# A new order for the first 15 microseconds of an attention and mixture-of-experts kernel

## What was changed

The query and key half of the weights has a load and a semaphore of its own, ahead of the value and projection half. Two small loads are waited for separately, and two loads move from ScalarE's queue to SyncE's. TensorE first runs 22 matmuls on a tile of ones, and 6 more in two other places. ScalarE runs a Copy of one column early. The low part of x of batch 0 is made on VectorE and no longer on GpSimd. The product of the value and projection weights comes after the first projection. VectorE's preparations are cut into two functions that run in step 0 and step 1, behind the row maxima.

```diff
-                sp.dma_start(w_raw[:].rearrange("p n d -> p (n d)"), w_attn).then_inc(w_loaded, 16)
+                sp.dma_start(w_raw[:, 0:2].rearrange("p n d -> p (n d)"), w_attn[:, 0:2 * D]).then_inc(qk_loaded, 16)
                 load_xt(0, 0)
                 load_xt(1, 1)
+                sp.dma_start(w_raw[:, 2:4].rearrange("p n d -> p (n d)"), w_attn[:, 2 * D:4 * D])\
+                    .then_inc(vp_loaded, 16)
                 load_x(0, 0)
+                sp.dma_start(tok_t[:], tokens).then_inc(tok_loaded, 16)
                 sp.dma_start(res_raw[:], res_w).then_inc(res_w_loaded, 16)
+                sp.dma_start(res_out[:], res_out_w.rearrange("(c p) d -> p c d", p=P)).then_inc(res_loaded, 16)
...
-                pe.wait_ge(w_loaded, 16 * W_DMAS)
+                def keep_busy(n):
+                    for _ in range(n):
+                        pe.matmul(psum[7][:, 0:P], ones_b[:], ones_b[:], start=True, stop=True)
+
+                pe.wait_ge(prep, 1)
+                keep_busy(22)
+                pe.wait_ge(qk_loaded, 16)
                 pe.matmul(psum[0][:, 0:D], w_raw[:, 0], w_raw[:, 1], start=True, stop=True).then_inc(prep_mm, 1)
+                pe.wait_ge(vecs_loaded, 16 * V_DMAS)
                 pe.matmul(psum[1][:, 0:1], w_raw[:, 1], b_q, start=True, stop=True).then_inc(prep_mm, 1)
-                pe.matmul(psum[2][:, 0:D], w_raw[:, 2], w_raw[:, 3], start=True, stop=True).then_inc(prep_mm, 1)
-                pe.wait_ge(prep, 2)
-                pe.wait_ge(prep_g, 4)
-                pe.matmul(psum[3][:, 0:D], bv_b[:], w_raw[:, 3], start=True, stop=False)
-                pe.matmul(psum[3][:, 0:D], ones_row[0:1, :], bproj_row[:], start=False, stop=True).then_inc(prep_mm, 1)
+                keep_busy(6)
...
+                pe.wait_ge(prep, 4)
+                pe.wait_ge(xtH_ready, 1)
+                pe.matmul(psum[0][:], aH[:], xtH[:, 0], start=True, stop=False)
                 pe.wait_ge(prep, 5)
-                project(0, 0)
-                pe.wait_ge(prep, 10)
-                pe.wait_ge(consts_loaded, 16)
+                pe.matmul(psum[0][:], aL[:], xtH[:, 0], start=False, stop=False)
+                pe.wait_ge(xtL_ready, 1)
+                pe.matmul(psum[0][:], aH[:], xtL[:, 0], start=False, stop=True).then_inc(z_done, 1)
+                pe.wait_ge(vp_loaded, 16)
+                pe.matmul(psum[4][:, 0:D], w_raw[:, 2], w_raw[:, 3], start=True, stop=True).then_inc(prep_mm, 1)
+                pe.wait_ge(prep, 2)
+                pe.wait_ge(prep_g, 4)
+                pe.matmul(psum[5][:, 0:D], bv_b[:], w_raw[:, 3], start=True, stop=False)
+                pe.matmul(psum[5][:, 0:D], ones_row[0:1, :], bproj_row[:], start=False, stop=True).then_inc(prep_mm, 1)
+                keep_busy(6)
...
-                act.dma_start(vecs[:], small).then_inc(w_loaded, 16)
-                act.dma_start(bproj_row[:], b_proj.rearrange("(a d) -> a d", a=1)).then_inc(w_loaded, 16)
-                act.dma_start(cst[:], consts).then_inc(consts_loaded, 16)
-                act.dma_start(tok_t[:], tokens).then_inc(tok_loaded, 16)
-                act.dma_start(res_out[:], res_out_w.rearrange("(c p) d -> p c d", p=P)).then_inc(res_loaded, 16)
+                act.dma_start(vecs[:], small).then_inc(vecs_loaded, 16)
+                act.dma_start(bproj_row[:], b_proj.rearrange("(a d) -> a d", a=1)).then_inc(vecs_loaded, 16)
+                act.wait_ge(prep, 1)
+                act.activation(table_in[:], ones_b[:, 0:1], ACT.Copy).then_inc(table_set, 1)
...
                 x_high(0, 0)
+                act.dma_start(cst[:], consts).then_inc(consts_loaded, 16)
+                x_high(1, 1)
                 act.wait_ge(prep, 6)
                 z_high(0, 0)
-                x_high(1, 1)
...
-                ve.wait_ge(prep_mm, 4)
+                ve.wait_ge(xtH_ready, 1)
+                ve.tensor_tensor(xtL[:, 0], xt_in[:, 0], xtH[:, 0].bitcast(F32), ALU.subtract).then_inc(xtL_ready, 1)
+                ve.wait_ge(prep_mm, 2)
                 ve.tensor_scalar(c_z[:], psum[1][:, 0:1], scale, None, ALU.mult).then_inc(prep, 1)
...
                 z_low(0, 0)
+                ve.wait_ge(prep_mm, 4)
+                ve.tensor_copy(w_vp[:], psum[4][:, 0:D]).then_inc(prep, 1)
+                ve.tensor_copy(b_vp[:], psum[5][:, 0:D]).then_inc(prep, 1)
+
+                def split_weights():
+                    ve.wait_ge(consts_loaded, 16)
+                    ve.tensor_copy(ident_b[:], ident).then_inc(prep, 1)
+                    ve.tensor_copy(upper_b[:], cst[:, P:2 * P]).then_inc(prep, 1)
+                    ve.memset(tsum[:, 0], 0.0).then_inc(prep_w, 1)
+                    ve.wait_ge(prep_w, 1)
+                    ve.wait_ge(res_w_loaded, 32)
+                    ve.tensor_copy(resH[:], res_raw[:]).then_inc(prep_w, 1)
+                    ve.wait_ge(prep_w, 2)
+                    ve.tensor_tensor(resL[:], res_raw[:], resH[:].bitcast(F32), ALU.subtract).then_inc(prep_w, 1)
...
                     if real(i - 3):
                         gate_sums(i - 3, v)
                         slots_and_coefs(i - 3, v)
+                    if i == 0:
+                        split_weights()
+                    if i == 1:
+                        pair_bias()
                     if real(i + 1):
                         z_low(i + 1, v)
...
-                x_low(0, 0)
+                po.wait_ge(xtL_ready, 1)
                 x_low(1, 1)
```

More of the change, by code:

```diff
@@ L241, in attention @@
             slo = sb("slo", [P, 2, J])
-            w_loaded = sem("w_loaded")
+            qk_loaded = sem("qk_loaded")
+            vp_loaded = sem("vp_loaded")
+            vecs_loaded = sem("vecs_loaded")
+            table_set = sem("table_set")
+            table_in = sb("table_in", [P, 1])
             emptied = sem("emptied")
@@ L292, in attention @@
             CS = 6
-            W_DMAS = 3
+            V_DMAS = 2
             def real(b):
@@ L446, in step @@
                         project(i + 1, v)
+                    if i == 0:
+                        pe.wait_ge(prep, 8)
+                        pe.wait_ge(consts_loaded, 16)
+                    if i == 3:
+                        pe.wait_ge(prep, 10)
                     if real(i - 3):
@@ new lines, in pair_bias @@
+                def pair_bias():
+                    ve.tensor_copy(bias_hi[:], bias_raw[:]).then_inc(prep_w, 1)
+                    ve.wait_ge(prep_w, 4)
+                    ve.tensor_tensor(bias_lo[:], bias_raw[:], bias_hi[:].bitcast(F32), ALU.subtract)\
+                        .then_inc(prep_w, 1)
+                    ve.wait_ge(prep_w, 5)
+                    ve.tensor_scalar(bias_lo[:], bias_lo[:], cst[0:2, 1:2], None, ALU.mult).then_inc(prep_w, 1)
+                    ve.wait_ge(prep_w, 6)
+                    ve.scalar_tensor_tensor(bias_sum[:], bias_hi[:].bitcast(F32), cst[0:2, 0:1], bias_lo[:],
+                                            ALU.mult, ALU.add).then_inc(prep_w, 1)
+                    ve.wait_ge(prep_w, 7)
+                    ve.wait_ge(zero_set, 1)
+                    ve.tensor_copy(bias_pair[:].rearrange("p j d -> p (j d)"), zero_t[:]).then_inc(prep_w, 1)
+                    ve.tensor_copy(ones_pair[:], zero_t[:, 0:P]).then_inc(prep_w, 1)
+                    ve.wait_ge(prep_w, 9)
+                    ve.tensor_copy(bias_pair[0:2], bias_sum[:].rearrange("p (a d) -> p a d", a=1)
+                                   .broadcast_to([2, J, D])).then_inc(prep_w, 1)
+                    ve.tensor_copy(ones_pair[0:2], ones_row[:]).then_inc(prep_w, 1)
@@ L835, in gpsimd @@
                 po.memset(expo[:, 2 * J:3 * J], -0.5).then_inc(prep_g, 1)
-                po.wait_ge(w_loaded, 16 * W_DMAS)
+                po.wait_ge(vecs_loaded, 16 * V_DMAS)
                 po.tensor_copy(bv_b[:], b_v.broadcast_to([P, P])).then_inc(prep_g, 1)
```

## What the kernel has to compute

```python
qkv = einsum('bsd,de->bse', x, w_qkv) + b_qkv
q, k, v = split(qkv, 3)
attn = softmax(q @ k.T / sqrt(128))
x = layernorm(x + (attn @ v) @ w_proj + b_proj)        # first layer norm
a = layer_norm(x, attn_nw, attn_nb)
gates = softmax(a @ wg); idx = argmax(gates)           # capacity: S / 8 tokens per expert
moe = gate * expert_mlp[idx](a)
res = gelu(a @ res_inter_w + res_inter_b) @ res_output_w + res_output_b
coef = softmax(a @ res_coef)
ffn = res * coef[0] + moe * coef[1] + x                 # x: input of this part
out = layernorm(x + ffn)
```

## Where the time went without the edit

| | before |
|---|---|
| median of 3 runs | 437.84 us (436.46 to 438.17) |
| profiled execution, its own time | 436.64 us |
| its span | 434.5 us |
| TensorE matmul busy | 402.9 us, 93% |
| VectorE busy | 324.6 us, 75% |
| ScalarE busy | 302.0 us, 70% |
| GpSimd busy | 289.3 us, 67% |

### One profiled run, no edit

How to read it: one execution, slowest core, us unless ns; L and a number is a source line. 1 busy time by engine, 2 the same in 40 slices (tenths; PEclk the granted TensorE clock), 3 DMA queues, 4 the chain that set the end, 5 groups by cost and what they waited for, 6 DMA issues and landing times. The chain is left out here.

```text
span 434.5 us, 8178 instructions
## 1 busy us (share of the span) xinstructions
PE 402.9 (93%) x2365; PEld 321.8 (74%) x2365; DVE 324.6 (75%) x1141; ACT 302.0 (70%) x614; POOL 289.3 (67%) x300
## 2 busy tenths in 40 slices
PE   4699999999999999988999999999999999999950
PEld 3567767777777777765887888888877899999950
DVE  4655777778887777776418999999993688988760
ACT  2467777887777777777657788788776967657620
POOL 3415578887777777775550476666667479999864
PEclk9999999999999999999999999999999999999985
DMA  5645133444111111400023242333111232343201
GB/s 188 248 147 176 48 112 136 141 158 155 64 62 55 55 32 31 127 6 8 8 58 121 81 107 86 90 110 101 54 37 38 82 95 97 111 135 97 87 36 48
DMA packets 26514, 39.42 MB, mean 91 GB/s; under 512 B 4656, under 2 KB 9905, under 8 KB 26470
## 3 DMA queue, kind: packets, MB, share of 16 engines
q1 hardware_dynamic: 21412, 34.35, 24.3%
q0 software_dynamic: 4096, 4.08, 3.2%
q10 hardware_dynamic: 962, 0.47, 0.4%
HBM read 22.10 MB, written 21.23 MB: 100 GB/s over the span
## 5 line engine op out<-in xcount | busy, mean ns | idle before, releaser
L1068 POOL DMA_INDIRECT moe_dram<-e_out,s_in x64 | 66.8, 1044 | 52.4 <-ACT e_out L1017 36.3
L213 POOL DMA_INDIRECT slots_dram<-rows,slot_all x64 | 63.3, 989 | 39.4 <-DVE slot_all L658 24.8
L178 PEld LDWEIGHTS bank<-res_out,h 128*128 128x128 f32 x480 | 62.1, 191 | 5.0 <-ACT h L164 0.3
L178 PE MATMUL bank<-res_out,h 128*128 128x128 f32 x480 | 62.8, 275 | 0.1
L164 ACT ACTIVATE h<-bank,vecs 128x512 f32<-128x512 f32 x64 | 43.1, 684 | 27.8 <-PE bank L159 27.8
L375 PE MATMUL bank<-probT,x_in 128*128 128x512 f32 x128 | 57.8, 593 | 0.8 <-issue 0.8
L512 ACT ACTIVATE prob<-bank,nmax 128x512 f32<-128x512 f32 x64 | 43.9, 688 | 18.1 <-DVE nmax L619 18.1
L1215 POOL TENSOR_SCALAR res<-y,mean,rs 128x128 f32<-128x128 f32 x64 | 54.3, 860 | 2.7 <-issue 2.3
L1006 ACT ACTIVATE h<-bank,vecs 128x512 f32<-128x512 f32 x64 | 43.9, 689 | 14.5 <-PE bank L957 8.3
L619 DVE TENSOR_REDUCE nmax<-bank 128x1 f32<-128x512 f32 x64 | 43.8, 690 | 6.5 <-PE bank L366 6.5
L1109 DVE TENSOR_TENSOR hL<-h,hH 128x512 fp32r<-128x512 f32 x64 | 45.9, 717 | 2.2
(11 more groups left out here) (158 smaller groups left out, 1017.6 us busy)
## 6 DMA issues: line engine op xcount, KB each, us to landing
slots_dram<-empty_t SPq DMA_DIRECT2D x4, 1056.0 KB, 6.6
s_in<-slots_dram SPq DMA_DIRECT2D x16, 264.0 KB, 2.7
xt_in<-x_T SPq DMA_DIRECT2D x16, 256.0 KB, 2.8
x_in<-x_tok SPq DMA_DIRECT2D x16, 256.0 KB, 2.6
moe_dram<-zero_t SPq DMA_DIRECT2D x4, 1024.0 KB
moe<-moe_dram SPq DMA_DIRECT2D x16, 256.0 KB, 2.9
out<-res SPq DMA_DIRECT2D x16, 256.0 KB, 2.0
wi_in<-inter_w SPq DMA_DIRECT2D x8, 256.0 KB, 3.1
```

Source lines behind the costliest of these rows:

```text
L178: mm = pe.matmul(R, h2[:, u, c, j * P:(j + 1) * P], res_out[:, c], start=False, stop=(c == IC - 1), skip_group_check=True)
L213: po.indirect_dma_start(out=slots_dram, out_offset=bass.IndirectOffsetOnAxis(ap=slot_all[:, b, j:j + 1], axis=0), in_=rows[:, b, j], in_of ...
L1068: po.indirect_dma_start(out=moe_dram, out_offset=bass.IndirectOffsetOnAxis(ap=s_in[:, t % RING, j, D:D + 1].bitcast(U32), axis=0), in_=e_o ...
```

## Timing with the edit

New time over old: 0.984, so faster.

The changed kernel took 430.56 us (median of 6 runs, 429.83 to 431.63), the kernel before beside it 438.04 us (436.46 to 438.26). The ratio is 0.984, with a 95% interval of 0.982 to 0.986. The profiled execution of the changed kernel took 431.12 us, with a span of 429.2 us.

What follows compares the result with a forecast made beforehand. TensorE is busy 27.87 of 28 us from 32 us on, so what counts is when it gets there: second scores some 6.1 us earlier, 437.8 - 6.1 = 431.7 us, range 430.0 to 434.6 us.

Steps and rivals of the forecast that it cites:

- The sum of the start: Start of the kernel: first scores about 8.1 us, first maximum near 9.1 us, first exponential 6.3 us and second scores 6.1 us earlier.
- slow first scores: First scores of batch 0: if still slow, they pace the four row maxima and 2.3 us is lost, giving 434 us.
- A delay of some tenths by the moved split: VectorE in step 0: the split of the residual weights, moved there, may delay the second z_low by some tenths.
- no longer stands behind four matmuls: Ahead of the first scores: c_z freed from four matmuls, one of three reasons for first scores 2.0 us earlier.
- The 2.0 us: Start of the first scores: estimated at about 8.1 us in place of 10.11 us, 2.0 us earlier.
- The step that was too small: After the second scores: TensorE is full and keeps their lead of some 6.1 us, so 437.8 us becomes 431.7 us.
- The other side: Second and third batch: moved preparations delay z_low by 2 to 3 us each, TensorE slows in new gaps; 438 us, not faster.

## Afterwards

### Why the prediction was right, and where a step of it was not

**The main cause.** VectorE's preparations no longer stand between the first scores and their row maxima, and TensorE computes these scores fast enough to feed the maxima. Together with an earlier start this brings the scores of the second batch from 21.43 us to 15.21 us, 6.22 us earlier. With the preparations alone put back in front of the maxima, only 1.08 us of that was left (a time of 435.78 us, beside 438.22 us for the kernel before).

**How the parts share the 6.22 us.** Starting from the kernel before, the new order alone gave 1.75 us, matmuls on constants added to it another 2.89 us (4.64 us for both), and the rest of the change, the earlier start, the last 1.58 us. The same constants without the new order gave nothing: the second scores came 0.32 us later and the time was 437.23 us beside 437.92 us, a ratio of 0.999 (0.997 to 1.002). So order and clock are worth 4.64 us together and 1.75 and -0.32 us alone. The shares depend on the order in which the parts are added: taken out of the whole change, the matmuls on constants cost 2.40 us, which leaves the earlier start 2.07 us beside slow scores (3.82 us less 1.75 us). With slow scores the maxima wait for matmuls (1.28 us apart, against 0.69 us that a maximum takes); with the preparations in front, fast scores are only ready sooner for a VectorE that is busy, and behind the idle time of about 4 us TensorE ran at the lower level of its clock again (granted clock 0.50, eight transposes in 1.91 us in place of 1.03 us).

**The sum of the start held.** The prediction put the first scores at 8.1 us, the first maximum at 9.1 us, the first exponential 6.3 us earlier and the second scores 6.1 us earlier; the trace has 8.05 us, 9.06 us, 6.26 us and 6.22 us. It also priced slow first scores at 2.3 us of lost gain; with the matmuls on constants taken out, the second scores lost 2.40 us, and the median time 3.00 us (433.56 against 430.56 us). A delay of some tenths by the moved split did not appear: the next `zL` waited 0.46 us for ScalarE.

**One reason in it was wrong.** It said that the first scores come earlier because, among other things, `c_z`, the constant that is added in z, no longer stands behind four matmuls. Before the change `c_z` was ready at 6.79 us, and the projection that `zH` needs too ended only at 8.27 us, so `c_z` was not on the path. Two other things held the projection until 6.62 us, as the timeline of the kernel before shows:

```profile
5.16 1.26 POOL L843 TENSOR_TENSOR xtL<-xt_in,xtH 128x512 fp32r<-128x512 f32 x1 [1.06 <-ACT xtH L499]
5.22 1.35 DVE L598 TENSOR_TENSOR aL<-a_f,aH 128x128 fp32r<-128x128 f32 x1
...
5.80 0.79 PE L357 MATMUL bank<-bproj_row,ones_row 1*128 1x128 f32 x2
...
6.62 0.80 PE L400 MATMUL bank<-xtH,aH 128*128 128x512 f32 x1
```

TensorE had the value and bias products ahead of it in its own stream, the last of them until 6.59 us, and `aL`, which took 1.35 us beside the subtraction of GpSimd, ended at 6.57 us. Then came slow matmuls. So the matmuls that the prediction named did matter, but as work of TensorE ahead of the projection and not as a wait of `c_z`. In the changed kernel these products stand behind the projection, VectorE makes `xtL` itself behind `aL`, `aL` takes 0.29 us and ends at 5.02 us, the projection starts at 5.21 us, and its second matmul takes 0.40 us in place of 0.63 us. No run separates these parts. The 2.0 us was right, this part of the reason was not.

**The size.** The prediction took 6.1 us off a time of 437.84 us, and got 431.7 us; the medians came out 7.5 us apart (438.04 and 430.56 us), the fastest executions 6.6 us (436.46 and 429.83 us). The step that was too small is the last one, that the time moves by the lead of the second scores and nothing else. Within the traces it does, to 0.5 us, but for one thing: behind the same 1.7 us of idle time at the start of the residual phase the clock stood at its lower level for a while in three of the eight executions traced (the changed kernel, the changed kernel without the matmuls on constants, and the kernel before with the new order and 29 and 12 such matmuls). The stretch behind this gap took 5.73 to 6.16 us there, against 4.57 to 4.59 us in the other five, and the rest of the span 222.8 to 223.2 us in all eight. These three executions took longer than the median of their kernel, the five others less. The traced execution of the kernel before, 436.64 us and without the loss, is near the fastest; five of its six runs took 437.84 to 438.26 us. Of the changed kernel three runs lie near its fastest and three 1.3 to 1.8 us above it, among them the traced one. A loss of this size in the slower runs of both would give much of the 1.3 us between 6.22 and 7.5 us, but the other runs have no traces, so that is not shown. Nor is the excess peculiar to the whole change: with the preparations put back in front, the median fell by 2.44 us for a lead of 1.08 us. Whether the share of slower runs is chance or belongs to a kernel stays open.

**The other side.** The prediction named one way to no gain: that the moved preparations delay `zL` (the low part of z) of the second and third batch by 2 to 3 us each. They do not: VectorE had finished them and waited 0.46 and 0.72 us for ScalarE.

### What to carry to other kernels

In a pipeline whose steady state is full, what counts at the start is the first operation of the second round; follow the path to it, and move work that nobody needs yet behind the first link of that path, into time in which its engine waits anyway. Matmuls on constants are worth only what waits for TensorE behind them: let them run without a gap into the real work, and first take away whatever would leave TensorE idle just after. Try such parts in combination as well as alone, since here two that were worth 1.75 us and nothing alone were worth 4.64 us together.

### What the runs showed of the hardware

**The clock and the gap.** In the kernel before with 22 matmuls on constants in front, 0.69 us of idle time followed them and TensorE stayed slow until 15 us; with 29 and no gap it was fast at about 5 us. In the changed kernel the first product followed the 22 without a gap and 6 more came behind it, and TensorE was fast at 5.51 us, so the number 22 alone does not explain the slow case; the gap was not varied by itself. With the preparations back in front, after 4.00 us of idle time, the granted clock read 0.50, the 1.2 GHz level, and a matmul of 512 columns took 0.63 us in place of 0.39 us. Behind the 1.7 us of idle time at the start of the residual phase the clock stayed up in five traces and was low for a part of the next stretch in three (0.71 over 5.8 us in the changed kernel). The Trainium skill, page "TensorE: Matmul & The Clock Gate", section "What's actually happening", says that the array's clock is gated by how busy TensorE has recently been, with 1.2 and 2.4 GHz as the two levels; the traces agree.

**The clock column at the start.** In the first 15 us of the kernel before, the profile gives a granted clock of 1.00 while its matmuls take 0.63 us, the duration that goes with 0.50 in the changed kernel with the preparations back in front (15 to 18 us). The first matmuls at full pace come at 14.9 us, and the column does not change there. At the start of these programs the speed has to be read from the durations of the matmuls.

**VectorE beside GpSimd.** Some short VectorE operations that start just behind a long GpSimd one end only with it. In the changed kernel's timeline:

```profile
20.35 1.36 POOL L880 TENSOR_TENSOR xtL<-xt_in,xtH 128x512 fp32r<-128x512 f32 x1 [4.65 <-ACT xtH L524]
20.51 1.29 DVE L814 CAST ones_pair<-zero_t 128x128 fp32r<-128x128 f32 x1
```

The cast took 1.29 us and ended at 21.80 us, GpSimd at 21.71 us; with the preparations in front, where GpSimd was idle, the same cast took 0.22 us. The Trainium skill, page "Advanced Engine Details and Errata", section "Mode Summary", says that VectorE's second port to the on-chip memory is shared with GpSimd, and that GpSimd's instructions and those of VectorE that use two ports block each other; the cast agrees. The subtraction `aL` was held in the same way, 1.35 us against 0.29 us; in which mode it ran no run here shows. Not every operation is held: in the changed kernel `zL` at 13.74 us took 0.75 us while GpSimd worked from 13.21 to 15.70 us, and the same 0.75 us at 23.10 us, with GpSimd idle.
